# Eight expert-row buffers laid over idle tiles, and destinations made four blocks at a time

**Profiler page.** The page is one execution under the profiler, slowest core; times in us unless marked ns, Lnnn a source line. Parts: engine busy times, 40 slices in busy tenths (PEclk is TensorE's granted clock), DMA queues, the critical chain, the costliest instruction groups (busy, mean ns, idle before and its releaser), DMA issues.

```text
span 595.8 us, 17903 instructions
## 1 busy us (share of the span) xinstructions
PE 500.6 (84%) x4818; PEld 391.6 (66%) x4819; DVE 502.1 (84%) x1539; ACT 396.9 (67%) x938; POOL 340.0 (57%) x338
## 2 busy tenths in 40 slices
PE   1778889888888887466789999999999999888883
PEld 1556656566655655325578888888888888556662
DVE  1588888898888988868379999999999999579997
ACT  2777666777777665466366666666667676677771
POOL 5222777787878887767026666666666677700000
PEclk9998889999999999767999999999999999999998
DMA  8474666555555554623323233233323222089922
GB/s 263 156 222 148 186 185 180 181 195 181 181 181 199 195 181 137 185 94 112 98 70 89 84 89 88 84 89 87 85 84 89 89 74 68 12 295 271 291 63 72
DMA packets 86228, 83.87 MB, mean 141 GB/s; under 512 B 8412, under 2 KB 66418, under 8 KB 86194
## 3 DMA queue, kind: packets, MB, share of 16 engines
q1 hardware_dynamic: 77266, 65.78, 36.5%
q0 software_dynamic: 8928, 17.67, 8.9%
HBM read 52.73 MB, written 27.41 MB: 135 GB/s over the span
## 4 chain that ended last, share of the span: by engine, by line
PE 44%; DVE 18%; issue 12%; POOL 11%; ACT 8%; DMA 3%; SPq 1%; ACTq 1%; DVEq 0%; POOLq 0%
PE ps L1285 9%; POOL expert_rows L436 7%; PE ps L1269 6%; PE ps L1288 5%; PE ps L1271 5%; PE ps L1270 5%; PE ps L1121 5%; DVE x_all L999 3%; PE ps L1258 2%; DVE h_lo L885 2%; ACT h_hi L540 2%; DVE work L653 2%; ACT adj_sb L539 1%; DVE work L643 1%; POOL expert_out L457 1%
## 5 line engine op out<-in xcount | busy, mean ns | idle before, releaser
L457 POOL DMA_INDIRECT expert_out<-y_sb,dest x142 | 149.1, 1050 | 89.3 <-issue 60.3
L436 POOL DMA_INDIRECT expert_rows<-xr,idx x128 | 137.9, 1077 | 53.7 <-issue 35.4
L604 ACT ACTIVATE adj_sb<-ps,b 128x256 f32<-128x256 f32 x284 | 111.2, 474 | 65.4 <-PE ps L1271 59.2
L1285 PE MATMUL ps<-w,h_hi 128*128 x568 | 97.4, 273 | 1.9 <-DVE h_lo L1021 1.2
L1021 DVE TENSOR_TENSOR h_lo<-adj_sb,h_hi 128x1024 f16<-128x1024 f32 x71 | 87.5, 1233 | 2.4
L1269 PE MATMUL ps<-xb,w 128*128 128x256 f16 x284 | 77.7, 274 | 3.5 <-issue 1.1
L1288 PE MATMUL ps<-w,h_lo 128*128 x568 | 78.0, 219 | 0.0
L1270 PE MATMUL ps<-xb,w 128*128 128x256 f16 x284 | 77.4, 273 | 0.0
L1271 PE MATMUL ps<-xb,w 128*128 128x256 f16 x284 | 77.4, 273 | 0.0
L1148 PE MATMUL ps<-work 128*128 128x128 f32 x512 | 63.3, 283 | 1.7 <-issue 1.4
L1148 PEld LDWEIGHTS ps<-work 128*128 128x128 f32 x512 | 60.3, 196 | 2.8 <-issue 2.6
(11 more groups left out here) (165 smaller groups left out, 1174.6 us busy)
## 6 DMA issues: line engine op xcount, KB each, us to landing
adj_sb<-in_adj_dram SPq DMA_DIRECT2D x16, 1024.0 KB
rows_sb<-expert_rows SPq DMA_DIRECT2D x71, 130.0 KB
work<-in_x_dram SPq DMA_DIRECT2D x32, 256.0 KB
work<-expert_out SPq DMA_DIRECT2D x16, 512.0 KB, 5.0
x_all<-work SPq DMA_DIRECT2D x16, 256.0 KB, 3.5
xn_t<-xc SPq DMA_DIRECT2D x16, 256.0 KB
xcb<-xn_t SPq DMA_DIRECT2D x16, 256.0 KB, 3.3
out_dram<-x_all SPq DMA_DIRECT2D x16, 256.0 KB, 2.2
```

What stands on the lines that cost most here:

```text
L436: pool.indirect_dma_start(rows, bass.IndirectOffsetOnAxis(ap=idx[:, p, j:j + 1], axis=0), xr[:, p, j % T].bitcast(I32), None).then_inc(sca ...
L457: pool.indirect_dma_start(ytok, bass.IndirectOffsetOnAxis(ap=dest[:, 2 * k + h:2 * k + h + 1], axis=0), y_sb[:, k % SAVES, h], None, bound ...
L604: last = act.activation(h_sb[:, q, c, 0:BLK], ps[:, 2 * q + c // 2, (c % 2) * BLK:(c % 2 + 1) * BLK], ACT.Gelu, bias=b1[:, bass.ds(e * FC ...
L1285: pe.matmul(ps[:, 4 + q, 2 * s * D:2 * (s + 1) * D], h_hi[:, q, c, s * P:(s + 1) * P], w, start=(c == 0 and s == 0), stop=False)
```

**Old kernel.**

- time, median of 3: 598.32 us (596.89 to 599.2)
- profiled execution: 597.87 us, span 595.8 us
- busy share of the span: PE 84%, VectorE 84%, ScalarE 67%, GpSimd 57%
- granted TensorE clock, mean: 0.967
- expert stage, about 295 to 515 us: slices 20 to 34 of 40 on the page
- PE in slices 20 to 34, tenths: 789999999999999
- chain that ended last: PE 44%, VectorE 18%, issue 12%, GpSimd 11%, ScalarE 8%, DMA 3%
- row loads of the expert stage: 71 of 130.0 KB
- queues that carry instructions: 17 packets of 0.28 MB in all, and 17 of 0.14 MB

**Reference program.**

```python
x = x + gnn(layernorm(x), adj)            # degrees, two gated branches, elu
x = x + ffn(layernorm(x))
# ffn:
shared = gelu(x @ W1s + b1s) @ W2s + b2s            # 128 -> 512 -> 128
topw, topi = top_k(softmax(x @ Wr), 2)              # 2 of 8 experts per node
h = gelu(einsum('bsd,edf->bsef', x, W1p) + b1p)     # W1p: 8 x 128 x 512
priv = einsum('bsef,efd->bsed', h, W2p) + b2p       # W2p: 8 x 512 x 128
return shared + sum of the two chosen priv, weighted by topw / sum(topw)
```

**Patch.** The two row buffers become eight, laid over the first part of `work`, whose graph-stage tiles are no longer used by then; the first eight loads are issued one after another without a wait on TensorE. The address of a block's rows was made by one VectorE operation for each block, four blocks ahead. Now two operations (a comparison and an addition) make those of four blocks, in every fourth block. A load into a buffer waits for the block eight before it. Since a buffer's number must be known in the code, the loops are unrolled further: TensorE's from two blocks to eight (8 trips in place of 32), VectorE's from four to eight, SyncE's from two to eight. The matrix products are the same, in the same order.

```diff
 META = 4
 SAVES = 4
 XCB = 4
+SLOTS = 8
+GROUP = 4
 BIG = 1.0e30
 LN_EPS, DEG_EPS = 1e-5, 1e-6
 
...
         tab_row = sb("tab_row", [P, NK], I32)
         tab_pad = sb("tab_pad", [P, E], I32)
         dest = sb("dest", [P, 2 * NK], I32)
+        primary = sb("primary", [P, GROUP, 2])
 
 
         h_sb = adj_sb
         h_hi = sb("h_hi", [P, 2, FC, 512], F16)
         h_lo = sb("h_lo", [P, 2, FC, 512], F16)
         deg_junk = h_hi[:, 0]
-        rows_sb = sb("rows_sb", [P, 2, 2, RW], F16)
+        rows_sb = work[:, 0:SLOTS * RW].bitcast(F16).rearrange("p (r s c) -> p r s c", r=SLOTS, s=2)
         rows_meta = rows_sb[:, :, :, 2 * D:RW].bitcast(F32)
         xb = sb("xb", [P, 2, 2, BLK], F16)
         y_sb = sb("y_sb", [P, SAVES, 2, D])
...
         xc_turned, xc_out, logits_done, gap_exp, rank_done, route, rows_go = (
             sem("xc_turned"), sem("xc_out"), sem("logits_done"), sem("gap_exp"), sem("rank_done"), sem("route"), sem("rows_go"))
         counted, count_done, pad_rows, tables = sem("counted"), sem("count_done"), sem("pad_rows"), sem("tables")
-        rows_in, y_saved, rows_turned, xb_out = sem2("rows_in"), [sem(f"y_saved{r}") for r in range(SAVES)], sem("rows_turned"), sem("xb_out")
-        dest_made = sem("dest_made")
+        rows_in, y_saved, rows_turned, xb_out = [sem(f"rows_in{r}") for r in range(SLOTS)], [sem(f"y_saved{r}") for r in range(SAVES)], sem("rows_turned"), sem("xb_out")
+        dest_cmp, dest_made = sem("dest_cmp"), sem("dest_made")
         up_done, h_done, split_hi, split_done, down_done, y_part, y_done = (
             sem("up_done"), sem("h_done"), sem("split_hi"), sem("split_done"), sem("down_done"), sem("y_part"), sem("y_done"))
         xcb_in, out_saved, gathered = [sem(f"xcb_in{r}") for r in range(XCB)], sem("out_saved"), [sem(f"gathered{r}") for r in range(RING)]
...
             for q in range(2):
                 sp.wait_ge(scattered[q], 16 * 2 * T * NB // 2)
 
-            def block_in(k, q, first):
+            for q in range(2):
+                sp.wait_ge(x2_saved[q], 16 * NB // 2)
+
+            def block_in(k, r, first):
                 row = sp.value_load(tab_row[0:1, bass.ds(k, 1)], min_val=0, max_val=PADROW)
                 if not first:
-                    sp.wait_ge(rows_turned, k - 1)
-                    sp.wait_ge(dest_made, k - 1)
-                sp.dma_start(rows_sb[:, q].bitcast(I32), rows[bass.ds(row, BLK), :].rearrange("(s p) c -> p s c", p=P)).then_inc(rows_in[q], 16)
-
-            for k in range(2):
+                    sp.wait_ge(rows_turned, k - SLOTS + 1)
+                sp.dma_start(rows_sb[:, r].bitcast(I32), rows[bass.ds(row, BLK), :].rearrange("(s p) c -> p s c", p=P)).then_inc(rows_in[r], 16)
+
+            for k in range(SLOTS):
                 block_in(k, k, True)
             for b in range(4, EARLY + XCB):
                 xc_in(b)
-            with sp.Fori(1, NK // 2) as half:
-                for q in range(2):
-                    block_in(2 * half + q, q, False)
-            for k in range(NK // 2 * 2, NK):
-                block_in(k, k % 2, False)
+            with sp.Fori(1, NK // SLOTS) as turn:
+                for r in range(SLOTS):
+                    if r % GROUP == 0:
+                        sp.wait_ge(dest_made, 2 * turn + r // GROUP - 1)
+                    block_in(SLOTS * turn + r, r, False)
+            for k in range(NK // SLOTS * SLOTS, NK):
+                if k % GROUP == 0:
+                    sp.wait_ge(dest_made, k // GROUP - 1)
+                block_in(k, k % SLOTS, False)
 
 
             def y_in(b):
...
                 dve.wait_ge(split_hi, k + 1)
                 dve.tensor_tensor(h_lo[:, q, :, 0:BLK], h_sb[:, q, :, 0:BLK], h_hi[:, q, :, 0:BLK], ALU.subtract).then_inc(split_done, 1)
 
-            def destinations(k, turn, q):
-                dve.wait_ge(rows_in[q], 16 * (turn + 1))
-                dve.scalar_tensor_tensor(out=dest[:, bass.ds(2 * k, 2)], in0=rows_meta[:, q, :, 1], scalar=t_ef[:, bass.ds(k, 1)],
-                                         in1=rows_meta[:, q, :, 0], op0=ALU.is_equal, op1=ALU.add).then_inc(dest_made, 1)
+            def compare(g, turn, half, n):
+
+                for i in range(n):
+                    dve.wait_ge(rows_in[half * GROUP + i], 16 * (turn + 1))
+                meta = rows_meta[:, half * GROUP:half * GROUP + n, :, 1]
+                dve.tensor_tensor(primary[:, 0:n], meta, t_ef[:, bass.ds(GROUP * g, n)].unsqueeze(2).to_broadcast([P, n, 2]),
+                                  ALU.is_equal).then_inc(dest_cmp, 1)
+
+            def destinations(g, half, n):
+                dve.wait_ge(dest_cmp, g + 1)
+                meta = rows_meta[:, half * GROUP:half * GROUP + n, :, 0]
+                dve.tensor_tensor(dest[:, bass.ds(2 * GROUP * g, 2 * n)].rearrange("p (k s) -> p k s", s=2), primary[:, 0:n], meta,
+                                  ALU.add).then_inc(dest_made, 1)
 
             def y_to_sbuf(k, turn, r, q):
                 e = dve.value_load(tab_e[0:1, bass.ds(k, 1)], min_val=0, max_val=E - 1)
...
 
             def block(k):
 
-                if k + 4 < NK:
-                    destinations(k + 4, (k + 4) // 2, k % 2)
+                g = (k - 1) // GROUP + 1
+                n = min(GROUP, NK - GROUP * g) if k % GROUP == 1 else 0
+                if n > 0:
+                    compare(g, g // 2, g % 2, n)
                 split(k, k % 2, k < 2)
+                if n > 0:
+                    destinations(g, g % 2, n)
                 if k:
                     y_to_sbuf(k - 1, (k - 1) // SAVES, (k - 1) % SAVES, (k - 1) % 2)
 
             dve.wait_ge(tables, TABLES)
-            for k in range(4):
-                destinations(k, k // 2, k % 2)
+            compare(0, 0, 0, GROUP)
+            destinations(0, 0, GROUP)
             for k in range(SAVES + 1):
                 block(k)
-            turns = (NK - 4) // SAVES
-            with dve.Fori(1, turns) as turn:
-                for i in range(SAVES):
-                    k = SAVES * turn + i + 1
-                    destinations(k + 4, 2 * turn + (i + 5) // 2, (i + 1) % 2)
+            pairs = (NK - 5) // SLOTS
+            with dve.Fori(0, pairs - 1) as pair:
+                for i in range(SLOTS):
+                    k = SLOTS * pair + GROUP + i + 1
+                    if i % GROUP == 0:
+                        compare(2 * pair + 2 + i // GROUP, pair + 1, i // GROUP, GROUP)
                     split(k, (i + 1) % 2, False)
-                    y_to_sbuf(k - 1, turn, i, i % 2)
-            for k in range(SAVES * turns + 1, NK):
+                    if i % GROUP == 0:
+                        destinations(2 * pair + 2 + i // GROUP, i // GROUP, GROUP)
+                    y_to_sbuf(k - 1, 2 * pair + 1 + i // SAVES, i % SAVES, i % 2)
+            for k in range(SLOTS * (pairs - 1) + GROUP + 1, NK):
                 block(k)
             y_to_sbuf(NK - 1, (NK - 1) // SAVES, (NK - 1) % SAVES, (NK - 1) % 2)
 
...
             def expert(k):
                 return pe.value_load(tab_e[0:1, bass.ds(k, 1)], min_val=0, max_val=E - 1)
 
-            def turn_rows(k, turn, q, first):
-                pe.wait_ge(rows_in[q], 16 * (turn + 1))
+            def turn_rows(k, turn, r, first):
+                q = r % 2
+                pe.wait_ge(rows_in[r], 16 * (turn + 1))
                 if not first:
                     pe.wait_ge(xb_out, k - 1)
                 for h in range(2):
                     for t in range(BLK // P):
                         last = pe.transpose(ps[:, 6 + q].bitcast(F16)[:, h * BLK + t * P:h * BLK + (t + 1) * P],
-                                            rows_sb[:, q, t, h * D:(h + 1) * D], ident16[:])
+                                            rows_sb[:, r, t, h * D:(h + 1) * D], ident16[:])
                 last.then_inc(rows_turned, 1)
 
             def up(e, k, q, first):
...
             turn_rows(1, 0, 1, True)
             for k in range(2):
                 up(expert(k), k, k, True)
-                turn_rows(k + 2, 1, k, False)
+                turn_rows(k + 2, 0, k + 2, False)
             for k in range(2):
                 up(expert(k + 2), k + 2, k, False)
-                turn_rows(k + 4, 2, k, False)
+                turn_rows(k + 4, 0, k + 4, False)
                 down(expert(k), k, k, True)
 
-            with pe.Fori(1, (NK - 4) // 2) as half:
-                four = pe.value_load(tab_four[0:1, bass.ds(2 * half, 1)], min_val=0, max_val=E ** 4 - 1)
-                for q in range(2):
-                    k = 2 * half + q
-                    up(four // E ** (q + 2) % E, k + 2, q, False)
-                    turn_rows(k + 4, half + 2, q, False)
-                    down(four // E ** q % E, k, q, False)
-            for k in range((NK - 4) // 2 * 2, NK):
+            turns = (NK - 6) // SLOTS
+            with pe.Fori(0, turns) as turn:
+                for i in range(SLOTS):
+                    k = SLOTS * turn + i + 2
```

(8 more changed lines are left out.)

**Forecast.** The prediction took TensorE as the expert stage's limit (39.63 of 40 us busy), VectorE close behind (37.74). Entry 2 us plus loop edge 2.3 us made 4.3 us less, so 594.3 us, range 590.5 to 600.0.

**Outcome.** Faster: a run takes 1.2% less time than it did.

The changed kernel took 592.01 us, the median of four runs (591.31 to 593.4), against 598.76 us for the kernel before in the same comparison: a ratio of 0.9882, 95% interval 0.9854 to 0.9909, so 6.8 us or 1.2% less. The span of the profiled execution went from 595.8 to 589.4 us.

What follows compares the result with a forecast made beforehand.

Steps and rivals of the forecast that it cites:

- the wait for rows at the entry: Expert-stage entry: with rows there beforehand, TensorE reaches the first down product 1.5 to 2.5 us earlier; counted as 2 us.
- the jump back of TensorE's loop: Expert loop edge: 0.19 us more per jump, 24 of 32 become straight code; half of 4.6 us counted, 2.3 us.
- making the addresses with fewer VectorE operations: Expert stage, VectorE: time saved by two address operations for four blocks buys nothing in the steady state by itself.
- The step that failed: Expert-stage steady state: TensorE is the limit and hides row loads, so eight buffers buy nothing by themselves.
- the late load at the entry: Stage entry: the load landing at 301.82, taken as the fourth block's, preceded the first down product at 304.07; load 2.17 us.
- The way to the other side: TensorE's unrolled body is fetched again at each of seven jumps back, costing 15 us, ending near 609 us; chance 0.15.

**Why the prediction was right in its direction and too small in its size.**

**The main cause.** The expert stage goes at the slower of two engines that lay some 0.05 us for a block apart. Before, TensorE paused 0.2 us or a little more at each of 31 jumps back, where a load of the expert table stood right behind the jump, and its two-block loop went at about 2.95 us for a block; VectorE could go at 2.90 us. The change unrolled both engines' loops and brought the rows early, so that neither held up the other: the blocks inside TensorE's loop of eight start 2.85 us apart, both engines can go at about 2.88 us with their jumps back included, and the time from the first to the last down product fell from 208.9 to 203.2 us, 5.7 us. The entry of the stage gave 1.5 us more. Together 7.2 us, of which 6.4 us are left in the profiled span (595.8 to 589.4 us) and 6.8 us in the medians (598.76 to 592.01 us).

**What held.** The prediction forecast 594.3 us, faster, and the time lies within its range of 590.5 to 600. It named the two right places: the wait for rows at the entry, for which it counted 1.5 to 2.5 us and the trace shows 1.5 us, and the jump back of TensorE's loop. It also held that making the addresses with fewer VectorE operations buys nothing by itself.

**The mis-sized term.** Of the 4.6 us that it reckoned for 24 jumps, the prediction counted half, 2.3 us, on the thought that the load of the expert table, which stays in every pair of blocks, would keep half of the pause. It does not: in the changed kernel the table is still read 32 times at 0.31 us, and inside the loop of eight no pause is left. Conversely, with the load taken out of the two-block loop (all its blocks then multiply by the same experts' weights) and all 31 jumps back left, the pause was gone as well and the kernel took 0.9902 of the time before (0.987 to 0.9933). The queue that feeds TensorE is ahead of it by 0.10 us or more behind a jump alone or a load alone, and has no lead left behind both (0.05 us). So the whole term was to be had. It was also read from a short jump: 0.19 us, where the prediction's own 26 waits of 5.8 us make 0.22 us each, and 24 of them 5.4 us. The stretch from the first to the last down product gave 5.7 us.

**The step that failed.** The prediction said that eight buffers buy nothing in the steady state by themselves, because TensorE was the limit at 39.63 of 40 us busy and VectorE at 37.74. For the kernel as it stood no run tests that; there VectorE waited for loads 0.7 us in all from 340 to 515 us. But the prediction then took TensorE's pauses as a gain of their own, with VectorE left out of the sum, and that is wrong. With TensorE's loop alone unrolled, two buffers and VectorE's loop of four kept, the kernel took 0.9965 of the time before (0.9941 to 0.9988), and the stretch from the first to the last down product became 1.6 us shorter in place of 5.7: VectorE's 2.90 us for a block had become the limit, and now late loads, for which VectorE waited in its address operation, went to the end. Loads held back as before, in a kernel with all loops unrolled and addresses made block by block, cost 2.3 us over the same kernel with early loads, and its VectorE waited 2.4 us for them. VectorE's loop of four, with loads early and four buffers, cost 1.2 us. Early rows and VectorE's longer loop were needed for the gain that the prediction gave to TensorE's jumps. The depth of eight was not: with four buffers in use throughout, VectorE waited for no load from 310 to 490 us.

**What was no part of it.** The two operations for four blocks' addresses. With one operation for each block put back into the changed kernel it took 590.62 us, 0.9839 of before (0.9808 to 0.9869), and 203.2 us from the first to the last down product, the same as with the change. Of the change's parts, this one gained nothing that these runs show.

**The entry, and a misread row.** The prediction took the late load at the entry for that of the fourth block. VectorE's rows show that it was the fifth's: its address, made four blocks ahead, stood in front of the first split. With the rows of four blocks loaded early and the fifth's still held back as before, the first split still waited, and the time was not told apart from before (0.9981, 0.9959 to 1.0002). That this term came out right was partly luck: the eight early loads include the fifth, which the prediction did not know to be the one that mattered. With four buffers, where the fifth load waits only for the first block's transposes, the entry took the same 6.9 us.

**The way to the other side did not come.** It was that TensorE's longer loop is fetched again at each jump back, for about 15 us. The queue of instructions carried 17 packets before and 19 after (0.28 and 0.31 MB), 19 also with TensorE's loop alone unrolled, and the jumps back cost about 3.07 - 2.85 = 0.22 us each: the longer code came once and was not fetched anew in each of eight trips. The Trainium skill, "Runtime: NRT & Kernel Launch", section "Instruction fetch mechanics", says that a taken branch to a target outside the fetched window stalls for a fetch. No run here shows such a stall, in the loop of eight blocks either.

**Still open.** 0.6 us of the difference between TensorE's loop alone and the full change is not assigned. What early rows throughout, or VectorE's longer loop, are worth with all other loops as before, no run shows.

**What to carry to other kernels.**

When the busiest engine has pauses to give back, ask for the next engine's time for one unit of work, its own jump back included, before counting the gain: here it was 2.90 against 2.95 us. By that difference the pauses alone would have brought about 0.05 x 64 = 3.2 us over the blocks of the loop, an estimate; with the table load taken out of the two-block loop, which ended the pauses and left VectorE as it was, the stretch became 3.6 us shorter. An operation that waits for a load in an engine's fixed order turns a late load into lost time as soon as that engine has no slack; count blocks to see which load it is. A load into a register right behind a jump back is worth moving away from it, or the loop worth unrolling, where the pause there (here 0.2 us) lies on the limiting engine.

**What the hardware showed that was not expected.**

- A 0.31 us register load in the middle of TensorE's code cost nothing that shows, and nor did a jump back without a load (2.85 us across it); a load right behind the jump cost 0.17 to 0.33 us (spacings of 3.02 to 3.18 against 2.85 us).
- The compare-and-branch of a jump back took 0.22 us (median) in the rows of TensorE's queue and 0.06 us in those of VectorE's. The Trainium skill, "Advanced Engine Details and Errata", section "Control Flow Timing", gives about 108 ns for a compare-and-branch; these traces show twice that on TensorE and half of it on VectorE.
- VectorE's jump back made a block longer by 0.32 to 0.35 us in its loop of four (3.14 to 3.17 against 2.82 us) and by 0.46 to 0.48 us in its loop of eight (3.28 to 3.30 against 2.82 us), so the branch itself is the smaller part of what is lost there.
